# One fp32 TensorE product replaced by two fp16 products of a split operand, in the first combining stage of a two-layer transformer kernel

### What is the reference?

```python
x = L0_attn_x                                    # (8, 1024, 256)
x = x + _L0_attn_ref(_layernorm(x), ...)         # 16 heads of 16, window of 128, then Wp and bp
x = x + _L0_ffn_ref(_layernorm(x), ...)          # top 2 of 8 experts, and one shared expert
x = x + _L1_attn_ref(_layernorm(x), ...)         # block-sparse attention, 16 heads of 16
x = x + _L1_ffn_ref(_layernorm(x), ...)          # ternary weights
return x
```

```python
att = jax.nn.softmax(energy / scaling, axis=-1)
out = jnp.einsum('bhqk,bhkd->bhqd', att, v)
out = out.transpose(0, 2, 1, 3).reshape(B, N, E)
return jnp.einsum('bne,fe->bnf', out, Wp) + bp
```

### Which lines change?

The 0/1 matrix `spread` becomes fp16. ScalarE writes the reciprocals times 4096 as fp16 (`rec_hi`), and DVE writes what is left of them as fp16 (`rec_lo`), each in two halves of 512 columns. One fp32 product per half chunk becomes two fp16 products that add up in the same PSUM tile. The factor 4096 is divided out in the scalar of `share`. The two ScalarE steps stand ahead of its copy of the weights.

```diff
@@ class Shares
-        self.spread = ctx.enter_context(nc.sbuf_tensor(f"{tag}_spread", [P, B * EC * P], F32))
+        self.rec_hi = ctx.enter_context(nc.sbuf_tensor(f"{tag}_rec_hi", [P, N], F16))
+        self.rec_lo = ctx.enter_context(nc.sbuf_tensor(f"{tag}_rec_lo", [P, N], F16))
+        self.spread = ctx.enter_context(nc.sbuf_tensor(f"{tag}_spread", [P, B * EC * P], F16))
...
+    def high(self, act, half):
+        cols = slice(half * CH, half * CH + CH)
+        act.wait_ge(self.ready, half + 1)
+        act.activation(self.rec_hi[:, cols], self.rec[:, cols], ACT.Copy, scale=SHS).then_inc(self.high_done, 1)
+
+    def low(self, dve, half):
+        cols = slice(half * CH, half * CH + CH)
+        dve.wait_ge(self.high_done, half + 1)
+        dve.scalar_tensor_tensor(out=self.rec_lo[:, cols], in0=self.rec[:, cols], scalar=SHS, in1=self.rec_hi[:, cols],
+                                 op0=ALU.mult, op1=ALU.subtract).then_inc(self.low_done, 1)
...
     def over_rows(self, pe, out, c, e):
         if c < 2:
             pe.wait_ge(self.set, 3)
-            pe.wait_ge(self.ready, c + 1)
+            pe.wait_ge(self.low_done, c + 1)
         at = ((c // 2) * EC + e) * P
-        return pe.matmul(out, self.spread[:, at:at + P], self.rec[:, (c % 2) * CH:(c % 2) * CH + CH],
-                         start=True, stop=True)
+        cols = slice((c % 2) * CH, (c % 2) * CH + CH)
+        pe.matmul(out, self.spread[:, at:at + P], self.rec_hi[:, cols], start=True, stop=False)
+        return pe.matmul(out, self.spread[:, at:at + P], self.rec_lo[:, cols], start=False, stop=True)
@@ stage_combine, scalar
+            for half in range(2):
+                shares.high(act, half)
             act.wait_ge(s_w, 16)
             act.activation(wh[:, :, :], w32[:, :, :], ACT.Copy, scale=WS).then_inc(s_wh, 1)
@@ stage_combine, vector
-                    dve.scalar_tensor_tensor(out=att[:, c % 2, e, :], in0=ot[:, c % OR, e, :], scalar=AS,
+                    dve.scalar_tensor_tensor(out=att[:, c % 2, e, :], in0=ot[:, c % OR, e, :], scalar=AS / SHS,
                                              in1=pb[c % 2][e][:, :], op0=ALU.mult, op1=ALU.mult).then_inc(shared, 1)
...
             for c in range(2):
                 shares.invert(dve, c)
+                shares.low(dve, c)
                 share(c)
```

More of the change, by code:

```diff
@@ L53 @@
 AS = 64.0
+SHS = 4096.0
 HS = 64.0
@@ L882, in __init__ @@
         self.rec = ctx.enter_context(nc.sbuf_tensor(f"{tag}_rec", [P, N], F32))
-        self.spread = ctx.enter_context(nc.sbuf_tensor(f"{tag}_spread", [P, B * EC * P], F32))
+        self.rec_hi = ctx.enter_context(nc.sbuf_tensor(f"{tag}_rec_hi", [P, N], F16))
+        self.rec_lo = ctx.enter_context(nc.sbuf_tensor(f"{tag}_rec_lo", [P, N], F16))
+        self.spread = ctx.enter_context(nc.sbuf_tensor(f"{tag}_spread", [P, B * EC * P], F16))
         self.loaded, self.set, self.ready = sem("sums_loaded"), sem("spread_set"), sem("rec_ready")
+        self.high_done, self.low_done = sem("rec_high"), sem("rec_low")
     def load(self, dma):
```

### What did one profiled run look like?

How to read it: one execution, slowest core, us unless ns; L and a number is a source line. 1 busy time by engine, 2 the same in 40 slices (tenths; PEclk the granted TensorE clock), 3 DMA queues, 4 the chain that set the end, 5 groups by cost and what they waited for, 6 DMA issues and landing times. The chain is left out here.

```text
span 2454.4 us, 73430 instructions
## 1 busy us (share of the span) xinstructions
PE 2211.0 (90%) x25549; PEld 1345.7 (55%) x25549; DVE 1842.1 (75%) x5599; ACT 1662.4 (68%) x3892; POOL 1071.4 (44%) x1370
## 2 busy tenths in 40 slices
PE   7979999999968788879999994986999999999776
PEld 4643444444335576768888883653444444444354
DVE  5539999999738677744445454875999999999298
ACT  7955888888833555425445453873699999999644
POOL 3534666666654566636666663642000000000076
PEclk9987999999989899989999997997799999999878
DMA  7552333333232666746563344675232232332243
GB/s 235 192 185 73 91 91 91 91 91 91 65 100 74 142 185 185 171 114 135 133 141 93 92 90 136 215 255 187 59 77 77 79 78 76 79 76 68 65 145 100
DMA packets 363697, 289.65 MB, mean 118 GB/s; under 512 B 228400, under 2 KB 296752, under 8 KB 363344
## 3 DMA queue, kind: packets, MB, share of 16 engines
q1 hardware_dynamic: 349616, 248.24, 37.7%
q0 software_dynamic: 12960, 35.60, 4.7%
q10 hardware_dynamic: 768, 1.12, 0.2%
HBM read 133.53 MB, written 123.69 MB: 105 GB/s over the span
## 5 line engine op out<-in xcount | busy, mean ns | idle before, releaser
L737 ACT ACTIVATE a_pr<-a_pst 128x384 f32<-128x384 f32 (+3 forms) x2176 | 908.7, 485 | 117.6 <-PE a_pst L772 79.9
L772 PE MATMUL a_psc<-a_ke,a_qe 52*128 52x128 f16 (+5 forms) x3072 | 647.9, 290 | 32.5 <-DMA a_ke<-mrow 29.1
L689 DVE TENSOR_REDUCE a_mx<-a_psc 128x1 f32<-128x384 f32 (+2 forms) x1152 | 566.9, 564 | 18.7 <-PE a_psc L772 13.6
L772 PE MATMUL a_pst<-a_qe,a_ke 53*128 53x128 f16 (+5 forms) x3072 | 563.9, 281 | 2.8 <-ACT a_pr L737 0.4
L833 PE MATMUL a_po<-a_pr,a_ve 128*17 128x128 f32 (+3 forms) x10496 | 562.8, 302 | 2.0 <-ACT a_pr L737 1.2
L684 DVE CUSTOM_DVE_ANT_0 a_cut<-a_psc,row_mask 128x384 bf16<-128x384 f32 (+1 forms) x1024 | 472.7, 521 | 23.2 <-PE a_psc L772 11.4
L772 PEld LDWEIGHTS a_pst<-a_qe,a_ke 53*128 53x128 f16 (+1 forms) x3072 | 209.5, 94 | 331.4 <-ACT a_pr L737 188.6
L655 POOL TENSOR_SCALAR_AFFINE_SELECT a_pr<-a_pr 128x512 f32<-128x512 f32 x448 | 276.1, 637 | 163.2 <-ACT a_pr L737 163.2
L772 PEld LDWEIGHTS a_psc<-a_ke,a_qe 52*128 52x128 f16 (+1 forms) x3072 | 223.3, 94 | 143.6 <-DVE a_mx L689 44.5
L833 PEld LDWEIGHTS a_po<-a_pr,a_ve 128*17 128x17 f32 x10496 | 193.7, 96 | 191.5 <-issue 116.8
L635 POOL TENSOR_SCALAR a_mneg<-a_mx 128x32 f16<-128x32 f32 x64 | 18.6, 291 | 632.0 <-DVE a_mx L693 587.7
(11 more groups left out here) (234 smaller groups left out, 4184.1 us busy)
## 6 DMA issues: line engine op xcount, KB each, us to landing
a_qe<-qx SPq DMA_DIRECT2D x378, 64.0 KB, 2.6
a_ke<-kx SPq DMA_DIRECT2D x378, 64.0 KB, 2.6
vx<-p_vst SPq DMA_DIRECT2D x32, 544.0 KB, 3.1
a_ve<-vx SPq DMA_DIRECT2D x64, 272.0 KB, 3.1
qx<-p_stg SPq DMA_DIRECT2D x64, 256.0 KB, 3.2
kx<-p_stg SPq DMA_DIRECT2D x64, 256.0 KB, 3.1
ox<-a_ost SPq DMA_DIRECT2D x256, 64.0 KB
x_res<-x SPq DMA_DIRECT2D x16, 512.0 KB, 8.9
```

What stands on the lines that cost most here:

```text
L689: dve.tensor_reduce(out.unsqueeze(1), psc[(u * n_s + n) % RING][:, 0:width], AXX, ALU.max)\
L737: act.activation(pr[s % SLOTS][:, h // 2, h % 2, 0:width], pst[prob_slot(u, n) % RING][:, 0:width], ACT.Exp, scale=scale).then_inc(p_ready, 1)
L772: last = pe.matmul(out[:, col:col + count], stat, mov(tok, count), start=(k == 0), stop=(k == len(pieces) - 1), skip_group_check=True, til ...
```

### How fast was the old version?

| what | value |
|---|---|
| median of 3 runs | 2454.11 us |
| the 3 runs | 2454.63, 2454.11, 2451.03 us |
| span of the profiled execution | 2454.4 us |
| PE busy | 2211.0 us (90% of the span) |
| DVE busy | 1842.1 us (75%) |
| ACT busy | 1662.4 us (68%) |
| POOL busy | 1071.4 us (44%) |
| the combining stage, from the load of the sums to the last statistics | 698.68 to 789.03 us of the span |

### What was expected?

The prediction took TensorE to bound the stage before and DVE after: 2454.1 - 5.4 (steady chunks) + 0.4 (start) = 2449.1 us, range 2446.3 to 2452.5.

### Faster or slower?

About level: a run takes 0.3% less time than it did.

| | before | after |
|---|---|---|
| median | 2453.09 us (6 runs) | 2446.53 us (6 runs) |
| lowest and highest | 2449.15, 2454.63 us | 2439.86, 2448.99 us |
| ratio, 95% interval | | 0.997 (0.9959 to 0.9981) |
| span of the profiled execution | 2454.4 us | 2447.3 us |
| combining stage: issue of the load of the sums to the start of the step that merges the statistics | 90.39 us | 82.54 us |

By the ratio the kernel became faster by 0.3%, 7.4 us (4.7 to 10.1); the two medians are 6.6 us apart.

The account below looks back on a forecast made before the run.

Parts of the forecast that it names:

- TensorE sets the pace before: Steady chunks of the combining stage: TensorE never idles and sets 4.34 us a chunk, while DVE waits 0.42 us.
- passes of 0.43 us: Front of a chunk: an fp32 product of 512 columns runs as two passes; four passes make 1.72 us.
- the fp16 front costs 0.87 us: Front of a chunk after the change: four fp16 products of 512 columns cost about 0.87 us.
- DVE becomes the bound: Steady chunks: TensorE's chunk falls to about 3.5 us, below DVE's 3.92, so only 0.42 us is gained.
- the 0.85 us: Steady chunks: the predicted fall of TensorE's time per chunk, to about 3.5 us.
- DVE alone needs 4.34 - 0.42 = 3.92 us a chunk: Steady chunks: DVE's own work, taken as the 4.34 us period less its 0.42 us standstill.
- 13 x 0.42: Steady part: 13 of 16 chunks show DVE's wait in full, a gain of 5.4 us.
- the start costs 0.4 us of the gain: Stage start: added steps and halved products come to nothing, give or take 0.5 us; 0.4 us put against the gain.
- 2 x 1.7 us less against 2.64 us more: Stage start: second half's spread about 1.7 us sooner, against steps of 0.63 (ScalarE) and 0.69 us (DVE), twice.
- the 1.5 us that the forecast allowed for: Stage start: TensorE, working less, may leave its low clock later and give back up to 1.5 us.
- the clock might fall when TensorE idles in each chunk: Steady chunks: clock falls to 1.2 GHz, 7.0 us a chunk, kernel about 2488 us; slower by over 0.2% had chance 0.05.

### Why was the prediction right about what bounds the steady part and short on the size?

The main cause of the 0.3% (2453.09 to 2446.53 us) is that the products which spread the reciprocals over the rows (the front of a chunk) take 0.86 us of TensorE's time a chunk as fp16 pairs, where they took 1.72 in fp32. TensorE set the pace of this stage, 4.34 us for each chunk of 512 tokens; now VectorE (DVE) does, with 3.82 us. Thirteen steady periods fell from 56.40 to 49.72 us, 6.68 of the 7.85 us that the stage gave. Issuing every fp16 product twice, which puts only TensorE's time back, brought the period to 4.35 us and the stage to 90.95 us, where it had been 90.39 before the change.

- **That the kernel gets faster, to 2449.1 us (2446.3 to 2452.5).** The direction held. The median was 2446.53 us, just inside the lower end. The forecast gain was 5.0 us, 0.2%; the measured ratio of 0.997 is 7.4 us, 0.3% (4.7 to 10.1 us). In the traces the stage gave 2.85 us more than forecast: 1.28 in the steady part, 1.31 at the start, and 0.25 because its sums landed sooner, which the forecast did not name. That the kernel's 7.4 us and the stage's 7.85 lie so close may be luck in part: with every fp16 front product issued twice the kernel lost 3.6 us more than its stage did, and with the product of the low half left out it gained 2.9 us more, and neither is explained.
- **That TensorE sets the pace before, with passes of 0.43 us and a front of 1.72 us, and that the fp16 front costs 0.87 us.** Right; the fp16 front measured 0.86.
- **That DVE becomes the bound and only part of the 0.85 us is gained.** Right; how much is gained comes next. With the fp16 product of the reciprocals' low half left out as well, the period stayed at 3.82 us. Two more DVE operations a chunk, 0.66 us, raised it by 0.66 after the change and by 0.14 before.
- **That DVE alone needs 4.34 - 0.42 = 3.92 us a chunk.** This step failed: it is the term mis-sized in the steady part. DVE needs 3.82 us. The 0.42 is the gap between the displayed end of one add and the start of the next, and a displayed duration is here longer than the spacing of operations that don't wait: an add is displayed with 0.69 us, yet the next one starts after 0.59. The slack is the distance of the two adds under the wait, 1.10 us, less 0.59, which is 0.51. Thirteen times 0.51 is 6.6 us, and 6.68 was measured, where the forecast had 5.4 (13 x 0.42 is 5.5). Added to the kernel before, 0.66 us of DVE work raised the period by only 0.14 us, so the wait had room for 0.52. The Trainium skill (Perfetto Trace Analysis, Optimizing Scalar/DVE Operations) states that the write-acknowledgement half of a profiled DVE latency overlaps with the next instruction; the trace agrees that an end of it overlaps, here 0.10 of 0.69 us.
- **That the start costs 0.4 us of the gain.** This was the second step that failed. In the pair of traces the way from the first reciprocal to the second add was 0.91 us shorter. The forecast let the two new steps of each half (0.63 on ScalarE and 0.69 on DVE) cancel against the halved products; its own terms give 2 x 1.7 us less against 2.64 us more, and 0.70 us less was measured (15.48 us from the first reciprocal to the making of the weights' low half before, 14.78 after). That operation then took 0.69 instead of 1.19 us, 0.50 less. The third front was left out of the sum, though it is on the path as well, and was 0.85 us shorter (1.68 instead of 2.53). From the first product to the second add it was the other way, 4.93 instead of 3.80 us, 1.13 more: the granted clock was 0.50 in every microsecond until 725 us, through nearly all products of the first chunk, and its two adds came 2.13 us apart instead of 1.31. So a later clock did take back part of the gain, within the 1.5 us that the forecast allowed for. Whether the change causes that stays open. The kernel before, and the same kernel with two more DVE operations a chunk, both began the third front 16.72 us after the first reciprocal; then the clock differed, and the second add came at 23.05 and 21.36 us. The changed kernel, and the same with the two operations, began it at 15.53 and 15.52 us, with the second add at 22.14 and 21.63. So the change brings the third front 1.2 us forward in both pairs, and what the clock does behind it moves the second add by 0.5 to 1.7 us from one execution to the next.
- **That the clock might fall when TensorE idles in each chunk (to 2488 us).** It did not: the granted clock was 1.00 from 740 to 780 us, where TensorE came to wait in every chunk, and also from 740 to 760 us with TensorE busy for only 16.97 of 20 us when the product of the low half was left out.

The third front and the first product behind it, before the change:

```profile
718.91 2.73 PE L909 MATMUL c_pb<-c_rec,c_spread 128*128 128x512 f32 x4 [1.89 <-DVE c_wl L1038]
721.44 0.42 PE L68 MATMUL c_py<-c_wh,c_ah 128*128 128x256 f16 x1
```

And after it, where the next microseconds have the granted clock at half:

```profile
719.09 0.61 PE L925 MATMUL c_pb<-c_rec_hi,c_spread 128*128 128x512 f16 x1 [1.39 <-DVE c_wl L1057]
...
720.77 0.42 PE L69 MATMUL c_py<-c_wh,c_ah 128*128 128x256 f16 x1
```

```profile
723.00:724.00 1.00, 1.00 (x7) 0.69 (x6) 0.43 (x1) 0.00 (x0) 0.91 (x1) 0.50 0.84 285
724.00:725.00 1.00, 1.00 (x6) 0.72 (x5) 0.26 (x1) 0.00 (x0) 0.00 (x0) 0.50 0.48 182
```

The third figure from the end is the granted clock's share, 0.50 of 2.4 GHz.

### What carries over to other kernels?

Where two engines run close together, a faster first engine gains only the distance to the second, here 0.51 of 0.85 us a chunk, and leaving out one of the two fp16 products as well bought nothing more in the steady part. The next gain in the steady part would have to come out of DVE's work; no run took any away, and as TensorE's own chunk takes 3.48 us, an estimate from the two periods is 0.34 us a chunk at most. Take that distance from the spacing of starts (the spacing under the wait less the spacing of the same two operations back to back), not from the idle figure, which here was a fifth too small. A split with two more dependent steps at a stage's start can be free when it shortens the products that wait behind it: here the third front began 1.2 us sooner. And judge a stage's start from several traces: the clock's return alone moved it by 1.7 us.

### What did the runs show of the hardware that I had not expected?

The return of TensorE's clock at the start of the stage is not repeatable. The kernel before and the same kernel with more DVE work later run the same instructions up to the first statistics, and yet, by these windows of 1 us, the first had the granted clock at 0.50 (1.2 GHz) where the second had it at full speed (2.4 GHz). A row has the window, its length, the busy share of PE, PEld, DVE, ACT and POOL with their instructions, the granted clock, the DMA share and GB/s. The kernel before:

```profile
719.00:720.00 1.00, 1.00 (x3) 0.52 (x4) 0.00 (x0) 0.00 (x0) 0.87 (x1) 1.00 0.89 289
720.00:721.00 1.00, 1.00 (x3) 0.22 (x2) 0.69 (x1) 0.14 (x1) 0.00 (x0) 0.51 0.48 184
721.00:722.00 1.00, 1.00 (x4) 0.43 (x3) 0.32 (x1) 0.48 (x1) 0.44 (x1) 0.50 0.00 0
722.00:723.00 1.00, 1.00 (x7) 0.67 (x6) 0.37 (x1) 0.60 (x1) 0.72 (x1) 0.50 0.00 0
723.00:724.00 1.00, 1.00 (x9) 0.81 (x8) 0.07 (x1) 0.03 (x1) 0.89 (x1) 0.79 0.52 109
```

The kernel before with two more DVE operations a chunk:

```profile
720.00:721.00 1.00, 1.00 (x4) 0.35 (x3) 0.67 (x1) 0.00 (x0) 0.15 (x1) 1.00 0.97 363
721.00:722.00 1.00, 1.00 (x11) 0.90 (x10) 0.71 (x2) 0.78 (x2) 0.24 (x1) 1.00 0.09 35
722.00:723.00 1.00, 1.00 (x11) 0.90 (x10) 0.56 (x1) 0.48 (x1) 1.00 (x2) 1.00 0.13 29
```

In the first, TensorE had been busy without a break since 718.91 us when the clock fell from 2.4 to 1.2 GHz at about 720 us; before that it had stood still for 1.89 us. In both the third front began 16.72 us after the first reciprocal, and from there to the second add it was 6.33 against 4.64 us, so the fall cost 1.7 us. The Trainium skill (TensorE: Matmul & The Clock Gate, What's actually happening) calls the ramp run-variable, with 6, 11 or 14 slow matmuls in runs of one kernel; the two traces agree that one program meets different clocks.

The DVE operation that makes the low half of the weights took 0.68 or 0.69 us in three of the seven traces and 0.89, 0.90, 1.17 and 1.19 us in the others, with one form and size. Where it took long, a GpSimd subtraction had begun before it and ran on: in the kernel before GpSimd ran from 717.16 to 718.31 us, DVE's operation started at 717.67 and ended at 718.86.

```profile
717.16 1.15 POOL L1004 TENSOR_TENSOR c_al<-c_att,c_ah 128x512 f16<-128x512 f32 x1 [5.11 <-ACT c_ah L989]
...
717.67 1.19 DVE L1038 SCALAR_TENSOR_TENSOR c_wl<-c_w,c_wh 128x512 f16<-128x512 f32 x1
```

It ended 0.55 us after GpSimd's did; with every fp16 front product issued twice it was 0.55 us (719.47 to 720.02), in the kernel before with more DVE work 0.54 (718.51 to 719.05), and with the product of the low half left out 0.56 (714.72 to 715.28). Where the DVE operation took 0.68 or 0.69 us, the earlier subtraction was within 0.02 us of its end, and it was the next one, begun 0.05 us after the DVE operation, that took 1.65 us instead of its usual 1.16. After the change:

```profile
718.34 0.69 DVE L1057 SCALAR_TENSOR_TENSOR c_wl<-c_w,c_wh 128x512 f16<-128x512 f32 x1
718.39 1.65 POOL L1022 TENSOR_TENSOR c_al<-c_att,c_ah 128x512 f16<-128x512 f32 x1
```

The Trainium skill (SBUF — State Buffer, SBUF: two separate sides) states that a DVE operation with two SBUF inputs and a GpSimd operation that reads SBUF exclude each other for the whole instruction, whichever starts first. All seven traces fit it. No run was made to isolate it, so it is an inference here, worth up to half a microsecond once per stage.
